# A decoder layer: scan widths and values brought onto the rows of each head by DMA instead of TensorE, and five waits reordered

## The edit

- `rates` on TensorE is gone. The prologue computes the rate and 1/(1 + dt k) on the narrow rows; a DMA that repeats rows puts the rates on 128 partitions in the block before, and ScalarE takes `Ln(1 + scale * rate)` in place.
- `u_blocks` on TensorE is gone. Sixteen SBUF-to-SBUF transfers for each unit put the values on the rows of each head, and ScalarE masks them in place.
- `outputs` is split: the products of a chunk with its own values come first (`own_outputs`), those with the state later.
- `mix` adds both halves up in one bank, its first half stands ahead of the last outputs, and the keys and values of attention stand behind the outputs.
- ScalarE spreads unit 1's states ahead of the convolution's SiLU, and loads the square root's table early.
- The prologue stores the widths whole and turns them from memory to memory, for later sequences within the loop; the loop has a hint for its backward branch.

```diff
-    act = [("w", g) for g in range(G)] + bc(0, 20)
+    act = bc(0, 20)
...
-                    def rates():
-                        for g in range(G):
-                            ring_a(("w", g), wsel_sb[0:64, g * 128:g * 128 + 128], wk)
...
+        def log_rates(act):
+
+            for g in range(G):
+                act.activation(winv[:, g * T:(g + 1) * T], winv[:, g * T:(g + 1) * T], ACT.Ln,
+                               bias=unit_sb[:, :], scale=neg_a[:, g:g + 1]).then_inc(rates_done, 1)
...
+                    def value_blocks(u):
+
+                        sp.wait_ge(a_free, a_at[("ut", u)] + 1)
+                        for c in range(CT):
+                            for h in range(HG):
+                                first = u * UT + c * T
+                                sp.dma_start(room[32 * h:32 * h + 32, first:first + T],
+                                             u_tok[32 * c:32 * c + 32, :, :].rearrange("p t i -> p (t i)")
+                                             ).then_inc(blocks_loaded[u], 16)
...
+                                mine = u_bd(u)[:, c].rearrange("p t (m h d) -> p (t m) h d", h=HG, d=DH)[:, :, h, :]
+                                act.activation(mine, mine, ACT.Copy, scale=own_sb[:, h:h + 1]).then_inc(blocks_done, 1)
...
-                    keys()
-                    values()
+                    own_outputs(1)
                     outputs(1, 0)
                     outputs(1, 1)
+                    mix(0)
                     outputs(1, 2)
                     outputs(1, 3)
-                    mix()
+                    keys()
+                    mix(1)
+                    values()
...
-        with nc.Fori(0, B) as b:
+        with nc.Fori(0, B, hint_back_edge=True) as b:
```

More of the change, by code:

```diff
@@ L42 @@
 LN_STEPS = 2 * TT + 1 + TT
-DT_STEPS = 3 + (LOG_TERMS - 1) + 1 + 2 + 4
+DT_PAIRS = 4 + (LOG_TERMS - 1) + 1
+DT_BOTH = DT_PAIRS + 3
+DT_RATES = DT_BOTH + 5
+DT_STEPS = DT_RATES + (L - 1) + 2
 REC_STEPS = 2 + 2 * (L - 1)
@@ L59 @@
 ZZ, ZS, SZ, SS = range(4)
+ROWS = (B + 1) * 32
 class Counts:
@@ L452, in head_conv, with turn_rows, load_coef @@
                 ins.then_inc(conv_steps, one(conv_steps))
[L454 to L460, removed]
+        def turn_rows(queue, slot, k, u):
+            plain = scr_rows[bass.ds(slot * 32 + (ROWS * k + 16 * u), 16), :].rearrange("(s h) (t c) -> h s t c", h=HG, c=NC)
+            turned = scr_coef[bass.ds(slot * 16 + (2 * k + u) * HG, HG), :].rearrange("h (t s c) -> h s t c", s=UG, c=NC)
+            for h in range(HG):
+                queue.dma_start(turned[h], plain[h]).then_inc((turned_rows, turned_widths)[k][u], 16)
+        def load_coef(queue, slot, u, k):
+            for h in range(HG):
+                queue.dma_start(coef[32 * h:32 * h + 32, k, u * UT:(u + 1) * UT],
+                                scr_coef[bass.ds(slot * 16 + (2 * k + u) * HG + h, 1), :]
+                                .to_broadcast([NS, UT])).then_inc((coef_loaded, widths_loaded)[k][u], 16)
         def scale_coef(act, u):
-            act.wait_ge(coef_loaded[u], 16 * 2 * HG)
+            act.wait_ge(coef_loaded[u], 16 * HG)
             for g in range(u * UG, (u + 1) * UG):
@@ L466, in scale_coef, with load_rates @@
                                scale=neg_a[:, g:g + 1]).then_inc(coef_ready, 1)
-        def load_wk(sp, slot):
-            sp.dma_start(wk, scr_wk[bass.ds(slot * 64, 64), :]).then_inc(wk_loaded, 16)
+        def load_rates(sp, slot):
+            rows = scr_rate[bass.ds(slot * 32, 32), :].rearrange("(g h) t -> h g t", h=HG)
+            for h in range(HG):
+                sp.dma_start(winv[32 * h:32 * h + 32, :].rearrange("p (g t) -> p g t", g=G),
+                             rows[h].unsqueeze(0).to_broadcast([NS, G, T])).then_inc(rates_loaded, 16)
+        def log_rates(act):
+            for g in range(G):
+                act.activation(winv[:, g * T:(g + 1) * T], winv[:, g * T:(g + 1) * T], ACT.Ln,
+                               bias=unit_sb[:, :], scale=neg_a[:, g:g + 1]).then_inc(rates_done, 1)
         def load_factors(sp, slot):
@@ L478, in load_factors @@
                 else:
+                    sp.dma_start(dt_sb[rows, 0:TH],
+                                 scr_decay[bass.ds(slot * 32, 32), first:first + TH]).then_inc(late_loaded, 16)
                     sp.dma_start(dt_sb[rows, TH:2 * TH],
@@ L482, in load_last @@
         def load_last(sp, slot):
-            last = scr_ext[bass.ds(slot * 32, 32), T:T + NC].rearrange("(g h) c -> h g c", h=HG)
+            last = scr_decay[bass.ds(slot * 32, 32), T:T + 2 * NC].rearrange("(g h) (k c) -> h g k c", h=HG, k=2)
             for h in range(HG):
-                sp.dma_start(dt_last[32 * h:32 * h + 32, :].rearrange("p (g c) -> p g c", g=G),
-                             last[h].unsqueeze(0).to_broadcast([NS, G, NC])).then_inc(late_loaded, 16)
+                for k in range(2):
+                    sp.dma_start(dt_last[32 * h:32 * h + 32, k * G * NC:(k + 1) * G * NC].rearrange("p (g c) -> p g c", g=G),
+                                 last[h][:, k, :].unsqueeze(0).to_broadcast([NS, G, NC])).then_inc(late_loaded, 16)
         def unit_step(u, t):
@@ L533, in build, with store_rows @@
         exp_dt, sig_k, log_p, wide_c = (part(1, i) for i in range(4))
-        wide_d, wide_k, wide_q = (part(2, i) for i in range(3))
+        wide_d, wide_q = part(2, 0), part(2, 1)
+        decay_ext = NT[:, 3, UT:UT + T + 2 * NC]
+        wide_e = decay_ext[:, 0:T]
         dt_ext = NT[:, 3, UT + 1024:UT + 1024 + NC + T]
-        n_in = 16 * (len(CONSTS) + 12)
+        n_in = 16 * (len(CONSTS) + 10)
         first = {key: i for i, key in enumerate(HEAD)}
[L538 to L546, removed]
+        def store_rows(sp, k):
+            sp.wait_ge(dt_steps, (DT_PAIRS, DT_BOTH)[k])
+            sp.dma_start(scr_rows[ROWS * k:ROWS * k + 128, :], (wide_d, wide_c)[k]).then_inc(plain_rows[k], 16)
         with nc.Block() as block:
@@ L575, in _ @@
[L575 to L580, removed]
+                for k in range(2):
+                    sp.dma_start(scr_rows[ROWS * k + 32 * B:ROWS * k + 32 * B + 32, :],
+                                 xT[0:32, B * T:B * T + T]).then_inc(scratch, 16)
@@ new lines, in _ @@
+                store_rows(sp, 0)
+                sp.wait_ge(plain_rows[0], 16)
+                turn_rows(sp, 0, 0, 0)
+                sp.wait_ge(turned_rows[0], 16 * HG)
+                load_coef(sp, 0, 0, 0)
+                turn_rows(sp, 0, 0, 1)
+                sp.wait_ge(dt_steps, DT_RATES)
+                sp.dma_start(scr_rate[0:128, :], wide_q).then_inc(first_widths, 16)
+                sp.dma_start(scr_ext[0:128, :], dt_ext).then_inc(first_widths, 16)
+                sp.wait_ge(turned_rows[1], 16 * HG)
@@ L581, in _ @@
+                load_coef(sp, 0, 1, 0)
+                sp.wait_ge(dt_steps, DT_STEPS)
+                sp.dma_start(scr_decay[0:128, :], decay_ext).then_inc(first_widths, 16)
+                sp.wait_ge(first_widths, 48)
+                load_rates(sp, 0)
                 load_factors(sp, 0)
                 load_last(sp, 0)
[L583 to L594, removed]
@@ L601, in _ @@
-                sp.wait_ge(wk_loaded, 16)
-                sp.wait_ge(late_loaded, 16 * 10)
+                sp.wait_ge(scratch, 16 * 7)
+                sp.wait_ge(late_loaded, 16 * 16)
+                sp.wait_ge(rates_loaded, 16 * HG)
             @block.gpsimd
@@ L653, in _ @@
                 dve.tensor_tensor(wide_c, log_p, dt_ext[:, 0:T], ALU.mult).then_inc(dt_steps, one(dt_steps))
+                assert made(dt_steps) == DT_BOTH
+                dve.scalar_tensor_tensor(out=wide_e, in0=sig_k, scalar=K_MAX, in1=widths,
+                                         op0=ALU.mult, op1=ALU.mult).then_inc(dt_steps, one(dt_steps))
+                dve.scalar_tensor_tensor(out=wide_q, in0=widths, scalar=-1.0, in1=widths,
+                                         op0=ALU.mult, op1=ALU.mult).then_inc(dt_steps, one(dt_steps))
+                after()
+                dve.tensor_scalar(wide_e, wide_e, 1.0, None, ALU.add).then_inc(dt_steps, one(dt_steps))
+                after()
+                dve.reciprocal(wide_e, wide_e).then_inc(dt_steps, one(dt_steps))
+                after()
+                dve.tensor_tensor(wide_q, wide_q, wide_e, ALU.mult).then_inc(dt_steps, one(dt_steps))
+                assert made(dt_steps) == DT_RATES
+                for t in range(1, L):
+                    after()
+                    dve.tensor_tensor(wide_e[:, t * NC:(t + 1) * NC], wide_e[:, t * NC:(t + 1) * NC],
+                                      wide_e[:, (t - 1) * NC:t * NC], ALU.mult).then_inc(dt_steps, one(dt_steps))
+                after()
+                dve.tensor_copy(decay_ext[:, T:T + NC], wide_e[:, T - NC:T]).then_inc(dt_steps, one(dt_steps))
+                dve.tensor_tensor(decay_ext[:, T + NC:T + 2 * NC], wide_e[:, T - NC:T], widths[:, T - NC:T],
```

(124 more changed lines are left out.)

119 lines of the change are left out of this document (43 added, 76 removed).

## What the kernel has to compute

```python
dt = clip(softplus(params[..., 0] + dt_bias), DT_MIN, DT_MAX)
kd = K_MAX * sigmoid(params[..., 1]); A = exp(A_log)
value = silu(conv(x @ W_in)); u = value.reshape(B, T, H, DH)
def step(carry, inp):
    z, s = carry
    S = 1.0 / (1.0 + dt * k + (dt * dt) * A)
    z = S * (z - dt * A * s + dt * (Bz * u))
    s = s + dt * z + dt * (Bx * u)
    y = Cz . z + Cx . s
y = (y + skip * value) * silu(gate)
x = layernorm(x + y @ W_out)
```

## Baseline

| what | before |
|---|---|
| median of 3 runs | 1350.62 us (1345.52 to 1355.63) |
| the profiled execution | 1357.53 us, span 1355.9 us |
| prologue, up to the first matmul of the loop | 79.5 us, PE busy 6.16, DVE 46.89, ACT 17.05, granted clock 0.60 |
| pass 1 of the loop | 324.50 us, PE busy 267.15, DVE 233.06, ACT 135.95, granted clock 0.79 |
| whole span | PE 1057.9 us (78%), DVE 952.9 (70%), ACT 547.9 (40%) |

### Profiler output for the unedited kernel

One profiled execution on the slowest core, in us unless ns is written; L12 is line 12 of the kernel. 1 busy time (PEld: TensorE's weight loads), 2 busy tenths in 40 slices (PEclk: granted clock), 3 DMA queues, 4 the chain that ended last, 5 costly groups with the idle time before them and its releaser, 6 DMA issues. The chain is left out here.

```text
span 1355.9 us, 41168 instructions
## 1 busy us (share of the span) xinstructions
PE 1057.9 (78%) x17956; PEld 634.3 (47%) x17956; DVE 952.9 (70%) x2337; ACT 547.9 (40%) x1102; POOL 43.5 (3%) x93
## 2 busy tenths in 40 slices
PE   1069987866969997876888999786696999786687
PEld 0023554644633455554553356554463445564454
DVE  5665866866867746885787485785786774787568
ACT  2245542544325541435334544254432554243532
POOL 0000100002000100000200010000200010000020
PEclk7559985856978995665896898686696999677579
DMA  4632103005011113001301111200501101300230
GB/s 121 119 72 62 33 23 68 8 3 163 1 51 47 32 34 73 3 8 61 103 8 59 47 34 38 53 8 3 163 1 51 47 32 34 72 8 4 96 68 8
DMA packets 37955, 65.09 MB, mean 48 GB/s; under 512 B 19585, under 2 KB 27266, under 8 KB 34050
## 3 DMA queue, kind: packets, MB, share of 16 engines
q1 hardware_dynamic: 33538, 62.05, 16.9%
q10 hardware_dynamic: 4224, 0.26, 0.4%
HBM read 59.93 MB, written 2.70 MB: 46 GB/s over the span
## 5 line engine op out<-in xcount | busy, mean ns | idle before, releaser
L843 PE MATMUL bank<-NT,kappa_sb 32*32 32x32 f32 x8192 | 131.4, 230 | 49.2 <-issue 43.8
L843 PEld LDWEIGHTS bank<-NT,kappa_sb 32*32 32x32 f32 x8192 | 123.4, 144 | 81.9 <-issue 69.0
L741 PE MATMUL bank<-vP,wbc_sb 128*128 128x512 f32 x256 | 144.7, 648 | 0.8 <-ACT coef L1023 0.8
L727 PE MATMUL bank<-dX_sb,wsel_sb 64*128 64x512 f32 x64 | 56.4, 1069 | 102.1 <-PEq L689 65.7
L742 PE MATMUL bank<-vP,wbc_sb 128*128 128x512 f32 x256 | 135.6, 612 | 0.0
L507 DVE TENSOR_TENSOR NT<-NT,prod 128x256 f32<-128x256 f32 x279 | 118.5, 425 | 6.7
L499 DVE TENSOR_TENSOR prod<-NT,coef 128x256 f32<-128x256 f32 x279 | 118.0, 423 | 5.6 <-PEq L694 1.3
L1573 ACT ACTIVATE room<-bank,um_sb 128x512 f32<-128x512 f32 x68 | 46.7, 686 | 112.3 <-PE bank L1501 112.3
L818 PE MATMUL bank<-eye_sb,kappa_sb 128*32 128x128 f32 x2048 | 86.9, 323 | 5.6 <-issue 4.9
L727 PEld LDWEIGHTS bank<-dX_sb,wsel_sb 64*128 64x128 f32 x64 | 19.4, 312 | 134.2 <-issue 117.1
L742 PEld LDWEIGHTS bank<-vP,wbc_sb 128*128 128x128 f32 x256 | 50.6, 197 | 65.3 <-issue 65.3
(11 more groups left out here) (213 smaller groups left out, 1866.4 us busy)
## 6 DMA issues: line engine op xcount, KB each, us to landing
coef<-scr_coef SPq DMA_DIRECT2D x80, 256.0 KB, 7.9
wbc_sb<-in_Wbc SPq DMA_DIRECT2D x32, 512.0 KB, 3.6
NT<-in_fc1T SPq DMA_DIRECT2D x8, 1024.0 KB, 6.4
NT<-in_fc2T SPq DMA_DIRECT2D x4, 896.0 KB, 8.7
vP<-in_xT SPq DMA_DIRECT2D x8, 256.0 KB, 2.8
NT<-in_xT SPq DMA_DIRECT2D x1, 1024.0 KB, 5.0
xres<-in_x SPq DMA_DIRECT2D x4, 256.0 KB, 3.3
out_x<-room SPq DMA_DIRECT2D x4, 256.0 KB, 2.3
```

The lines of the kernel that those rows point to most:

```text
L727: pe.matmul(P[k % 2][:, :], weights, moving, start=True, stop=True).then_inc(a_full, 1)
L741: pe.matmul(o[:, :], wbc_sb[:, slot, c, 0, :], vP[:, 0, :], start=True, stop=False)
L843: last = pe.matmul(o[r, ch * L:ch * L + L], kappa[r, :], q[r, :], start=(j == 0), stop=(j == 1))
```

## Measured

New time over old: 0.9281, so faster.

The changed kernel takes 1254.33 us (median of 4 runs, 1249.41 to 1261.26) against 1353.12 us (4 runs, 1345.52 to 1356.31): 98.8 us less, a ratio of 0.9281 with a 95% interval of 0.922 to 0.9343. The profiled execution took 1255.32 us, with a span of 1251.8 us.

The account below looks back on a forecast made before the run. TensorE was taken to bound a pass's projections, a VectorE-ScalarE-TensorE relay its end. Savings of 8, 2, 11 and 2 us make 23 a pass, 92 in four; with the prologue's 5, 97, less about 12: 1266 us, between 1235 and 1298.

Parts of the forecast that it names:

- The tail: End of a pass: spreads follow the last state at 1250 us, norm ends near 1266 instead of 1277.9: 11 us saved.
- The start: Start of a pass: without TensorE's 14.7 us of spreading rates, ScalarE's logarithms, some 8 us, precede the first drain; 8 us saved.
- The turn: Loop's turn, where engines start 4 to 8 us after the last store: 2 us saved a pass.
- The middle: Middle of a pass: first unit's spreading of values, about 5 us of TensorE, brings perhaps 2 us beside VectorE's waits.
- The prologue: Prologue of 79.5 us: only its closing train of small stores goes, about 5 us; the first scan still needs turned widths.
- The eighth that I took off: Whole sum: about 12 us deducted for clock that the lighter TensorE loses and waits that come up behind.
- The way to the other side: SyncE's transfers come late, holding projections and outputs 25 us a pass, ending near 1355 us; slower by over 1%: 0.02.

## Review

### Why the prediction was right, and where its terms were off

**The main cause.** The kernel takes 98.8 us less (1353.12 to 1254.33 us) since its values no longer pass through TensorE, and above all since unit 1's no longer stand in the tail of a pass. With both units' values put back on TensorE, but early, the kernel took 1270.06 us (15.7 us more); with unit 1's also moved back to their old place, 1299.64 us (29.6 us more again). That is 45.3 us of the 98.8. In that last kernel ScalarE waited 14.73 us for the spread values in the last pass and masked them until 1201.9 us, though the last chunk state had been written at 1194.1 us; the tail of a pass, from the last chunk state to the second block, took 25.9 us instead of 18.1. So the larger part, 29.6 of the 45.3 us, is the place of the work and not the engine that does it: it was won with the values still on TensorE.

**The other shares, measured one by one.** Rates put back on TensorE: 1271.88 us, 17.6 us more. The order of the tail (keys, values and both projections back) undone: 1266.61 us, 12.3 us more, and 13.6 us on top of the late values (1313.28 us). The hint for the loop's backward branch alone, on the kernel before: 1339.15 against 1350.47 us, 11.3 us less. The prologue: 3.8 us in the traces. The sum of all is 15.7 + 29.6 + 13.6 + 17.6 + 11.3 + 3.8 = 91.6 us; the remaining 7 us aren't assigned, and are within what the medians are uncertain by. By the ratios to the kernel before instead of the medians, the early values, the late place and the order behind it come to 14, 35 and 11 us (each ratio is known to about 0.006, 8 us), 60 us together against 58.9; the rates come to 20 us, and the sum to 95 of 97 us. No run undid the split of the outputs or the factors that the prologue now computes, so no share of theirs is known.

**The time.** I had forecast 1266 us in a range of 1235 to 1298 us, faster with a chance of 0.95. It came to 1254.33 us; 84.6 us were expected to go (1350.62 less 1266) and 98.8 went.

**The tail, 11 us a pass: right in cause and sum, in part by luck.** Before, ScalarE's spreads of the chunk states ended 16 us after the last state and VectorE stood 11.00 us for the first half of the projection back; I read that unit 1's values and the order together held them. Place and order measured 29.6 + 13.6 = 43.2 us, 10.8 a pass. The estimate that both projections back would be in 12 us after the last state was too early (14.8 us: from 1154.9 to 1169.7), and the norm behind it took 4.4 us against my 4. So the tail itself shrank by 8.4 us (28.0 to 19.6), and 2.0 us more came from the stage ahead of it, the last chunk states (17.5 to 15.5), which I hadn't forecast. Undoing the order brought those 2 us back (17.4); but the kernel before with only the hint, its order the old one, took 15.5 us there too and 1.3 us more in the small products ahead, so what shortens that stage isn't settled.

**The start, 8 us a pass from the rates: mis-sized.** I had read that the rates on TensorE hold up the projections, and that afterwards ScalarE's logarithms, some 8 us, would set the first drain. The first projection did start 8.0 us later when the rates were put back. The logarithms set nothing: they took 5.75 us in the last pass, beside TensorE's wait for its weights, and ScalarE then waited 1.54 us for the first bank. But the four passes lost only 17.6 us, 4.4 each: with the rates ahead of them the projections took 92.1 us against 94.8, and the tail 17.3 against 19.6. I had taken the shift of a start for the shift of an end. The 2.7 us of the projections are clock: TensorE ran at the lower level in them for 9.0 us a pass without the rates and for 3.4 us with them, which by half the difference is 2.8 us. It was seen in the other kernels too: in the eight traces 11 of 12 passes with the rates on TensorE took 91.7 to 92.5 us for the projections, and 14 of 20 without them 94.3 to 97.4 us. Why the early start goes with it, and what shortened the tail, isn't settled.

**The turn, 2 us a pass, 8 in all: right in place, a little small.** The hint for the loop's backward branch gave 11.3 us over three turns. It doesn't shorten the barrier (4.2 us from store to first issue before, 4.4 with the hint); it takes TensorE's and ScalarE's late start of about 3 us away. The first pass gains nothing, which the prediction had not separated.

**The middle, 2 us a pass for unit 0's values: not measured alone.** Both units' values on TensorE, but early, cost 3.9 us a pass; no run put back unit 0's by themselves. Middle and tail together were 13 us in the forecast and 14.7 us in the runs (58.9 in four passes). I had argued that VectorE's waits stand beside these matmuls. In the trace with them (an execution 9.5 us above its median) the small products' stage was 6.5 us longer, and they ran in relay with ScalarE's masking: over the run TensorE stood 22.5 us for a masked bank and ScalarE 16.0 us for a spread one. What that delay then moves was not tested by itself.

**The prologue, 5 us: nearly.** 3.8 us came. The train of small stores is gone (VectorE's idle time before the loop fell from 8.30 to 1.45 us), but the first scan starts 3 us later, at 45.5 instead of 42.5 us, behind the extra decay arithmetic and the turned widths, and now it sets the end of the prologue.

**The eighth that I took off, 12 us, for clock that the lighter TensorE loses and for waits that come up: right for the rates, wrong for the whole.** The rates gave back some 14 us of the 32 that I had counted for them, about 11 of these as clock in the projections. But values and order brought 7 us and the hint 3 us more than counted, the prologue 1 us less, and 7 us aren't assigned. So it is luck that the sum before the discount (97 us) lies so near to 98.8.

**The way to the other side** was that SyncE's many transfers come late. They didn't. The transfers of 64 KB from SBUF to SBUF landed in 1.9 to 3.5 us (median 2.4), ScalarE never stood idle before one of its 128 masks, and in the last pass it began unit 1's at 1120.95 us, 18 us before the last small products. The Trainium skill, "DMA: Bandwidth & Descriptors", section "Anatomy of one DMA", puts a fixed 2.0 us and bytes over 436e3 per us on a transfer issued by GpSimd; as an estimate that is 2.15 us for 64 KB, and SyncE's took 2.4 here.

### What to carry to other kernels

Look at what an engine in a relay is doing when its next input becomes ready: ScalarE's 5.5 us of masking between the last state and its spreads cost 7.4 us a pass more there than the same work a few groups earlier. Try the new place before the new engine: moving the work gave 29.6 us here, and taking it off TensorE by DMA 15.7 us more. A busy engine can be relieved by a DMA even for a mere copy over rows, if the data is known long ahead of its use. A start that moves forward by 8 us isn't an end that moves by 8 us: judge a stage by its last instruction.

### What the runs showed that was not expected

- A hint on the loop's backward branch, in a body of some 10,000 instructions over all engines, was worth 11.3 us over three turns (ratio 0.9917, 0.9894 to 0.9941).
- The same wait of 2.1 us in the projections cost nothing in one pass and about 5 us in another. In pass 2 of the changed kernel the granted clock behind it was 0.52 for 10 us, and the projections took 98.3 us at 0.92; in pass 1 they took 93.2 us at 0.98. The kernel before has one such pass of four too (97.9 us at 0.92), the kernel with the rates back on TensorE none. What decides it in a single pass the traces don't show.
- A logarithm of 128x512 took 687 ns out of a bank in the kernel before and 798 ns in place from SBUF in the changed one. The source is the smaller part of that: with the rates back on TensorE the logarithm read a bank again, but now with the scale of each row as a further operand, and took 777 ns. So the scale goes with 90 ns and SBUF with 21; a mask of 128x128 took 368 ns out of a bank and 388 ns in SBUF. As busy time of ScalarE, in which neighbours overlap, the 32 logarithms went from 21.9 to 23.0 us and the 128 masks from 35.0 to 38.1 us, and ScalarE had the time. The group of the logarithms in the kernel before, with the rates back on TensorE, and as changed:

```profile
L1027 ACT ACTIVATE winv<-bank,unit_sb 128x512 f32<-128x512 f32 x32 | 21.9, 687 | 35.4 <-PE bank L727 32.7 <-issue 2.7
```

```profile
L1148 ACT ACTIVATE winv<-bank,unit_sb,neg_a 128x512 f32<-128x512 f32 x32 | 24.9, 777 | 29.5 <-PE bank L777 29.5
```

```profile
L491 ACT ACTIVATE winv<-winv,unit_sb,neg_a 128x512 f32<-128x512 f32 x32 | 23.0, 800 | 0.1
```
